# Three of the third layer's down products as three passes between rounded halves

**Profile.** The page is one execution under the profiler, slowest core; times in us unless marked ns, Lnnn a source line. Parts: engine busy times, 40 slices in busy tenths (PEclk is TensorE's granted clock), DMA queues, the critical chain, the costliest instruction groups (busy, mean ns, idle before and its releaser), DMA issues.

```text
span 160.7 us, 2945 instructions; the slowest of 8 cores (159.5 to 160.7 us)
## 1 busy us (share of the span) xinstructions
PE 151.5 (94%) x1059; PEld 120.8 (75%) x1059; DVE 111.6 (69%) x296; ACT 92.3 (57%) x170; POOL 32.4 (20%) x34
## 2 busy tenths in 40 slices
PE   7849999999989989999999999999999999899993
PEld 6624467677877878989966787888889977578992
DVE  4536956885768957767968789797837956764741
ACT  5505453459987856579675193866476632262720
POOL 2600314120139971000010100000000001115900
PEclk9956999999999999999999999999999999999999
DMA  5899999996893700019993019999999643000000
GB/s 60 264 286 333 295 281 319 341 308 227 264 291 118 255 4 4 0 43 357 286 288 110 0 57 286 287 313 333 329 349 357 237 146 124 6 0 0 0 0 33
DMA packets 9573, 30.48 MB, mean 190 GB/s; under 512 B 1484, under 2 KB 3543, under 8 KB 8024
## 3 DMA queue, kind: packets, MB, share of 16 engines
q1 hardware_dynamic: 9414, 30.30, 59.7%
q10 hardware_dynamic: 146, 0.01, 0.1%
HBM read 30.17 MB, written 0.13 MB: 189 GB/s over the span
## 4 chain that ended last, share of the span: by engine, by line
PE 79%; DVE 7%; DMA 6%; issue 2%; ACT 2%; SPq 1%; POOL 0%; DVEq 0%; ACTq 0%
PE ps L706 21%; PE ps L737 16%; PE ps L621 7%; PE ps L568 6%; DMA ct<-ctx_t 6%; PE ps L716 5%; PE ps L823 3%; PE ps L580 3%; PE ps L840 3%; PE ps L731 2%; PE ps L552 2%; PE ps L850 1%; PE ps L545 1%; PE ps L635 1%; DVE low_ring L1350 1%
## 5 line engine op out<-in xcount | busy, mean ns | idle before, releaser
L946 ACT ACTIVATE high_ring<-up_ring 128x1024 fp32r<-128x1024 f32 (+5 forms) x36 | 30.1, 886 | 10.5 <-DMA up_ring<-w_in 10.5
L1350 DVE TENSOR_TENSOR low_ring<-up_ring,high_ring 128x1024 fp32r<-128x1024 f32 (+4 forms) x30 | 28.7, 995 | 0.0
L737 PE MATMUL ps<-down_ring,ht 128*128 128x256 f32 (+2 forms) x116 | 27.8, 380 | 0.0
L706 PE MATMUL ps<-high_ring,xt_h 128*128 128x512 f32 (+5 forms) x72 | 27.1, 381 | 0.0
L706 PE MATMUL ps<-low_ring,xt_h 128*128 128x512 f32 (+5 forms) x72 | 25.2, 356 | 0.0
L501 POOL TENSOR_TENSOR rstd<-var_eps,mhalf 128x1 f32<-128x1 f32 x8 | 4.7, 590 | 91.4 <-DVE var_eps L1202 81.1
L737 PEld LDWEIGHTS ps<-down_ring,ht 128*128 128x128 f32 (+2 forms) x116 | 20.7, 190 | 2.5 <-issue 0.3
L706 PE MATMUL ps<-high_ring,xt_l 128*128 128x512 f32 (+5 forms) x72 | 19.8, 355 | 0.0
L1040 ACT ACTIVATE s_act<-ps,rstd 128x512 f32<-128x512 f32 (+5 forms) x18 | 10.8, 599 | 9.3 <-PE ps L706 9.1
L706 PEld LDWEIGHTS ps<-low_ring,xt_h 128*128 128x128 f32 x72 | 13.6, 189 | 1.7
L706 PEld LDWEIGHTS ps<-high_ring,xt_h 128*128 128x128 f32 x72 | 13.6, 189 | 1.6
(11 more groups left out here) (232 smaller groups left out, 254.2 us busy)
## 6 DMA issues: line engine op xcount, KB each, us to landing
up_ring<-w_in SPq DMA_DIRECT2D x11, 1024.0 KB, 9.1
down_ring<-w_in SPq DMA_DIRECT2D x12, 512.0 KB, 9.3
down_ring<-w_in SPq DMA_DIRECT2D x4, 384.0 KB, 7.9
up_ring<-w_in SPq DMA_DIRECT2D x2, 768.0 KB, 13.7
ct<-ctx_t SPq DMA_DIRECT2D x2, 512.0 KB, 8.8
cn<-ctx_n SPq DMA_DIRECT2D x1, 1024.0 KB, 11.9
up_ring<-w_in SPq DMA_DIRECT2D x2, 512.0 KB, 13.3
rest_w<-rest_in SPq DMA_DIRECT2D x1, 1024.0 KB, 15.5
```

Of the source, the lines that this page charges most:

```text
L706: last = pe.matmul(dst, src[:, k, :], half(g, a, a + group.width), start=p == 0, stop=p == len(parts) - 1)
L737: last = pe.matmul(ps[:, Y_BANK, 0:D], ht[0:size, g % 2, a:a + P], down_ring[0:size, slot, c * D:(c + 1) * D], start=first and c == 0, sto ...
L946: return act.activation(dst, src, ACT.Copy)
L1350: last = dve.tensor_tensor(low_halves(g, a, b), weights(g, a, b), highs(g, a, b).bitcast(F32), ALU.subtract)
```

**Old kernel.**

| what | us |
|---|---|
| median of 3 runs (lowest, highest) | 162.81 (162.66, 162.89) |
| the profiled execution's own time | 162.64 |
| its span on the slowest core | 160.7 |
| spans of all cores | 159.5 to 160.7 |
| TensorE busy | 151.5 (94%) |
| VectorE busy | 111.6 (69%) |
| ScalarE busy | 92.3 (57%) |
| GpSimd busy | 32.4 (20%) |

**Reference program.**

```python
def _L2_ffn_ref(...):                      # 256 -> 64 experts of 64 units, 8 chosen, and a shared one
    comb = ...                             # the gate of each expert for each token, zero if not chosen
    def body(acc, xs):
        wgu, wd, w_e = xs
        g, u = jnp.split(jnp.dot(h, wgu.T), 2, axis=-1)
        eo = jnp.dot(jax.nn.silu(g) * u, wd.T)
        return (acc + eo * w_e[:, None], None)
    ...
```

**Change tried.** The third, fifth and seventh groups of the third layer go into the list of groups whose down product is made in halves. ScalarE rounds their down weights (`high_down`) right behind the copy of the same group's turned hidden values, VectorE makes the low halves of these values (`low_hidden`) and then, newly, of these weights (`low_down`, in place in the ring of down weights, as GpSimd does it in the fourth layer), one step after the group's own hidden product and before that step's `low_up`. A semaphore of its own (`down_rest`) tells TensorE of it. GpSimd keeps the fourth layer's three groups.

```diff
-SPLIT_DOWN = [g for n in (3,) for g in range(BASE[n], BASE[n + 1] - 1)]
+SPLIT_DOWN = [BASE[2] + i for i in (2, 4, 6)] + list(range(BASE[3], BASE[4] - 1))
...
-            for g in SPLIT_DOWN:
+            for g in SPLIT_DOWN[-3:]:
...
                     pe.wait_ge(down_hi, split_downs(g))
-                    pe.wait_ge(down_lo, split_downs(g))
+                    if g < BASE[3]:
+                        pe.wait_ge(down_rest, split_downs(g))
+                    else:
+                        pe.wait_ge(down_lo, split_downs(g) - split_downs(BASE[3] - 1))
...
                         if g + 2 in SPLIT_DOWN and n == 3:
                             high_down(g + 2)
+                        if g in SPLIT_DOWN and n == 2:
+                            high_down(g)
...
-            for g in SPLIT_DOWN[:2]:
+            for g in (BASE[3], BASE[3] + 1):
                 high_down(g)
...
+            def low_down(g):
+                n = GROUPS[g].down_cols
+                dve.wait_ge(down_hi, split_downs(g))
+                dve.tensor_tensor(down_low[:, g % DOWN_SLOTS, 0:n], down_ring[:, g % DOWN_SLOTS, 0:n],
+                                  down_high[:, split_downs(g) % DOWN_HIGHS, 0:n].bitcast(F32), ALU.subtract).then_inc(down_rest, 1)
...
                         if g0 + i - 1 in SPLIT_DOWN:
                             low_hidden(g0 + i - 1)
+                            if n == 2:
+                                low_down(g0 + i - 1)
```

More of the change, by code:

```diff
@@ L293, in program @@
             "up_ps", "z_ready", "s_ready", "h_ready", "ht_ps", "ht_ready", "dn_ps"))
-        down_hi, down_lo, ht_lo = (sem(n) for n in ("down_hi", "down_lo", "ht_lo"))
+        down_hi, down_lo, down_rest, ht_lo = (sem(n) for n in ("down_hi", "down_lo", "down_rest", "ht_lo"))
         wg_ps, wr_ready, wgb_ready, a_ps, at_ps, ad_ready, o3_ps = (sem(n) for n in (
```

**Predicted.** TensorE was taken to bound the third layer; its 0.96 us saving would be spent idle, and VectorE's queue before the ninth group's turn adds 1.3 us: 162.81 + 1.3 = 164.1 us, range 163.1 to 164.7.

**After the run.** The kernel now needs 1.4% more time.

| | before | after |
|---|---|---|
| median of the runs (lowest, highest), us | 163.01 (162.66, 163.9) | 165.68 (163.63, 166.13) |
| ratio, 95% interval | | 1.0137 (1.0094 to 1.018) |
| the profiled execution's own time, us | 162.64 | 163.63 |
| its slowest core's span, us | 160.7 | 161.8 |
| its eight spans, us | 159.5 to 160.7 | 158.7 to 161.8 |

The ratio compares undisturbed executions alone: it leaves out one of 183.51 us of the kernel before, which the table doesn't show either, and one of 166.13 us after the change. The change makes the kernel 1.4% slower, about 2.2 us. The profiled execution is the quickest of the six after the change.

The account below looks back on a forecast made before the run.

Parts of the forecast that it names:

- TensorE sets the pace: Third layer: the chain of waits is an unbroken run of TensorE's work, with 1.73 us of down products per group.
- three passes save 0.3 us a group: Third layer's three changed down products: twelve passes take 1.41 us against 1.73, saving 0.32 us a group, 0.96 in all.
- the third and fifth groups pay for themselves: Third layer: VectorE has room for these two groups' added work, as it still idles 2.48 us before 119.17.
- VectorE's queue delays the ninth group's hidden product: End of third layer: that product ends about 130.2, TensorE's turn at 128.87 must wait for it, +1.3 us on the path.
- the rounding that "ends about 125.95": Seventh group: ScalarE's new rounding of down weights, 1.05 us a group, ends about 125.95; VectorE's new low half follows until 127.1.
- the eighth group's hidden product: Third layer: expected to stay ending at 125.0, because it waits for ScalarE, which waits for weights landing at 122.0.
- a saving denied: Third layer: the saved time is spent as idle time; the whole 0.96 us arrives only in the opposite case, 161.9 us.

**Why the kernel became slower, and where the prediction was right and wrong.**

**The main cause.** The seventh group's down weights need a rounding on ScalarE and a low half on VectorE before TensorE's three passes, and behind them in VectorE's queue stands the ninth group's hidden product, which TensorE needs soon, as the eighth and ninth groups are short. VectorE's added work holds that product up, so that TensorE waits 1.4 to 1.5 us on every core. On half of the cores the seventh group's down weights also land 0.4 to 1.2 us too late for their new, earlier reader, and TensorE waits another 0.8 to 1.4 us. Against this stand three savings of 0.3 us. With the third and fifth groups changed and the seventh left as it was, the kernel took 0.9972 of the time before (0.9923 to 1.0021). With the seventh group's weights merely transferred ahead of 0.79 MB of others it took 1.0036 (0.9995 to 1.0076). With all three groups changed, but the low half of the seventh's weights and TensorE's pass over it left out, it took 0.9998 (0.9954 to 1.0043). The change itself stands at 1.0137 (1.0094 to 1.018). So of its 1.4%, about 1.0% is the late landing, give or take 0.6%, and 0.4% VectorE's added work less the saving.

The traces show the same with less noise. This is how long the third layer took in the profiled execution of each kernel, from the start of its first down product to the start of the next stage's first matmul:

| kernel | cores without a late landing, us | cores with one, us |
|---|---|---|
| before | 31.7 to 31.8 (eight) | |
| the change | 32.2 (four) | 33.2 to 33.7 (four) |
| third and fifth group only | 31.1 (seven) | 32.0 (one, the third group's weights) |
| seventh group only | 32.8 to 33.1 (five) | 33.6 to 34.2 (three) |
| the seventh's down weights transferred earlier | 32.2 to 32.4 (eight) | |
| without that low half and its pass | 30.8 (three) | 30.8 to 32.2 (five) |

So the change costs every core 0.4 us, and a core on which the weights land late 1.4 to 1.9 us. The landing and the low half are links of one chain, and what each is worth alone doesn't add up: without the low half a late landing still cost up to 1.4 us on one core and nothing on another, and of the time won by leaving it out 0.5 us is TensorE's own pass.

**Right: TensorE sets the pace, and three passes save 0.3 us a group.** The prediction took 1.73 less 1.41 us; the third group's product took 1.43.

**Right: the third and fifth groups pay for themselves.** TensorE had no wait for them on the profiled core, neither in the change nor with these two groups alone. The gain of 0.6 us that this should give is there in the layer, which took 31.1 us in place of 31.7 to 31.8 on seven cores. Of the whole time it was measured as 0.3% with an interval that includes zero, and the mean span fell by only 0.2 us, so what arrives at the end stays open. On one of the eight cores the third group's own down weights came 1.0 us late, and TensorE waited 0.9 us, so this place isn't quite free either.

**Right: VectorE's queue delays the ninth group's hidden product.** The prediction put 1.3 us on the path from this. On core 1 of the profile, where no weights came late, VectorE did the low half of the hidden values, the low half of the down weights and the pair for the up weights without a pause, as the prediction listed them, and TensorE waited 1.4 us.

**Wrong: the rounding that "ends about 125.95".** This step took it for granted that the seventh group's down weights had landed when ScalarE came to them. In the kernel before, no engine waited for them, as their first reader was TensorE's down product, 27.4 us behind the layer's first one on core 0; the change moved their first reader, now ScalarE, to 24.4 us. Their landing could still be looked up, since the trace gives for each transfer the time from issue to landing. On the profiled core before the change (issue: start us, us; transfer: KB, us to landing):

```profile
111.44 0.33 SPq L454 DMA_DIRECT2D down_ring<-w_in  x1
down_ring<-w_in SPq DMA_DIRECT2D x1, 512.0 KB, 13.8
```

So they landed at about 125.2 us, 0.3 us after ScalarE would have come to them; on two other cores this was 0.3 and 0.7 us, and on five they were in time. After the change, on the slowest core, they landed at 124.4 us, 14.1 us after their transfer was issued at 110.29, behind two transfers of up weights for the fourth layer. ScalarE idled 1.20 us, VectorE 1.57 us, and TensorE waited 1.4 us that the forecast did not have. That the transfers share one queue in order was plain from the kernel. The Trainium skill says it of the engines, in "DMA: Bandwidth & Descriptors", section "Queues, rings and completion order": on each DMA engine, descriptors are consumed in ring order. The runs agree with it: with the transfer put one place earlier it landed 8.5 to 11.3 us after its issue in place of 11.3 to 14.1, and the waits of 0.4 to 1.2 us were gone on all eight cores.

**Wrong: one core was read for eight.** The prediction rested on the trace of one core, where the eighth group's hidden product stood waiting 0.53 us for an activation held up by up weights that landed at 122.0 us. It expected that product to end at 125.0 us still, and so counted the saving of the first two groups as lost. On the seven other cores that product had no such wait, and after the change the saving arrived: 1.4 us of waiting less 0.96 us saved leaves 0.4 to 0.5 us, which is what the layer shows on every core with no late landing, and what the whole time shows with the landing out of the way (0.4%). The two errors, a saving denied and a landing missed, nearly cancel by luck in the mean over the cores: the mean of the eight spans is 159.65 us in 21 runs of the kernel before and 160.82 us in five after the change, 1.2 us more, near the 1.3 us forecast. But the time is that of the slowest core, and that span rose by 2.1 us, from 161.01 to 163.14 us. A landing that comes late on some cores and not on others widens the spread, and the slowest of eight is likely to be one of them. That is the part of the excess over the forecast range that the traces show.

**Open.** The profiled execution, with late landings on four cores, took 163.63 us, inside the forecast range; the five others took 164.69 to 166.13 us and have no trace. Their clocks are on record. In two of them the slowest core (163.9 and 163.1 us) had a mean granted clock of 0.996 and 0.999, so a fall of TensorE's clock is hardly what made it long; in the three others (162.9 to 164.3 us) it was 0.969 to 0.975, and there it may be a part. Time lost ahead of the third layer may be another: in the profile with the earlier transfer one core took 163.6 us at full clock, and had begun that layer's down products at 100.93 us, where the seven others began at 97.4 to 98.7. Nor is the whole 1.4% explained: the kernel with only the seventh group changed has the same two waits and less saving, and yet measured 1.008.

**What to carry to other kernels.**

When work is put on an operand earlier than its present reader, look up when its transfer lands and what is queued ahead of it. That nobody waited for a buffer says nothing about how early it was filled; the time from issue to landing in the trace of the old kernel does. An engine's idle time in a stage is not free room for any work there: what counts is what stands behind the new operation in its queue, and how soon the engine that sets the pace needs that. With a time set by the slowest of several cores, read the step that you lean on in all of them.

**What the runs showed of the hardware that was not expected.**

TensorE's clock can fall behind a wait that is short beside the run. With the low half of the seventh group's weights put after other work, TensorE waited 1.9 us on two cores alike; on one the granted clock then stood at 0.61 and 0.54 over the next four microseconds, largely the lower level of 1.2 GHz, and the layer took 34.2 us, against 32.7 us on the other, whose clock stayed at 1.00. The Trainium skill, "TensorE: Matmul & The Clock Gate", section "What's actually happening", tells of the gate that the throttled state is the default and that activity releases it. The trace of the first core agrees, the clock being back at 1.00 from 131 us on, after a stretch of unbroken work; it does not show why one core fell and the other not.

The same transfers, issued in the same order, land at clearly different times on the eight cores of one execution. After the change, the seventh group's down weights took 11.3 us from issue to landing on one core and 14.1 us on another.
